# A pipelined patch, attention and feed-forward block: the steady turn's lists in a new order on four engines

### What is the reference?

```python
def forward(x, ...):
    loc = conv(x, pl_w, pl_b, stride=16)
    loc = dwconv(gelu(loc), pl_dw, pl_pw, pl_pwb)            # layer L
    g = gelu(conv(wavelet_packet(x), pg_w1, pg_b1))
    g = gelu(dwconv(g, pg_dw, pg_pw, pg_pwb))                # layer G
    glob = conv(g, pg_w2, pg_b2)                             # layer W2
    h = (1.0 - gate) * loc + gate * glob
    h = relu(dwconv(h, f1_dw, f1_pw, f1_pwb))                # layer F1
    h = relu(dwconv(h, f2_dw, f2_pw, f2_pwb))                # layer F2
    h = dwconv(loc + h, f3_dw, f3_pw, f3_pwb)                # layer F3
    ...                                                      # layer norm, class token
h = concatenate([forward(x, ...), txt])                      # 32 x 325 x 192
h = h + attention(layernorm(h))                              # q, k, v by two-layer MLPs; span 64
n = rmsnorm(layernorm(h)) * g_in
up, gate = split(round127(n) @ ternary(w_in).T)
y = rmsnorm(silu(gate) * up) * g_out
out = h + round127(y) @ ternary(w_out).T
```

### What was edited?

Only the function `turn` is laid anew, on TensorE, VectorE, ScalarE and GpSimd; every call is still made once in a turn. On TensorE a wait and the `keep_busy` behind it in the drain are put into a function `first_busy`, with the same instructions. Calls that no turn from 5 to 15 makes (under `first`, `late` and `LEFT`) are moved as well. The core of the diff:

```diff
 # ScalarE, from the embedding's output on
                 if on[1]:
                     embed_out(it - 1, EMB_BB)
                     ...
-                    products(it - 1, G_, range(0, 1))
+                    rounded_tokens(it - 6, 4)
                     mlp_out(it - 4, U_Q1, hq, 'qb1', ACT.Gelu, 0)
+                    products(it - 1, G_, range(0, 1))
                     products(it - 1, G_, range(1, 2))
-                    products(it - 1, G_, range(2, 3))
-                    products(it - 1, G_, range(3, 4))
-                    rounded_tokens(it - 6, 4)
-                    products(it - 1, G_, range(4, 5))
-                    mlp_out(it - 4, U_Q1, hq, 'qb1', ACT.Gelu, 1)
-                    products(it - 1, G_, range(5, 6))
+                    mean_square(it - 6, 3, par)
                     products(it - 3, F3_, range(0, 1))
+                    mlp_out(it - 4, U_Q1, hq, 'qb1', ACT.Gelu, 1)
                     mlp_out(it - 4, U_Q1, hq, 'qb1', ACT.Gelu, 2)
+                    gate_tanh(it - 6, 4, par)
                     products(it - 3, F3_, range(1, 2))
+                    products(it - 1, G_, range(5, 6))
+                    mlp_out(it - 4, U_K1, hk, 'kb1', ACT.Gelu, 0)
                     products(it - 3, F3_, range(2, 3))
-                    gate_tanh(it - 6, 4, par)
 ...
 # VectorE
                     taps(it - 3, F3_, 0)
-                    hidden_round(4, it - 6, 3, par)
                     taps(it - 3, F3_, 1)
+                    taps(it - 3, F3_, 2)
                     gated(it - 6, 4)
+                    hidden_round(1, it - 6, 3, par)
 ...
                     input_bn(it - 3, range(3, 6))
-                    hidden_round(2, it - 5, 1, odd)
-                    input_stats(it - 3)
-                    taps(it - 2, F2_, 0)
-                    hidden_round(3, it - 5, 1, odd)
-                    hidden_round(4, it - 5, 1, odd)
                     gated(it - 5, 2)
                     lifted(it - 5, 2)
+                    taps(it - 2, F2_, 0)
                     taps(it - 2, F2_, 1)
+                    input_stats(it - 3)
                     taps(it - 2, F2_, 2)
 ...
 # TensorE
-                    rounded_hidden_transposes(it - 6, 1)
                     mixed_values(it - 5, 2)
-                    ffn_out(it - 6, 1)
+                    rounded_hidden_transposes(it - 6, 1)
                     embed_chunk(it - 1, EMB_BB, range(0, 2))
-                    rounded_token_transposes(it - 6, 3)
+                    ffn_out(it - 6, 1)
                     embed_chunk(it - 1, EMB_BB, range(2, 4))
-                    ffn_in(it - 6, 3)
+                    rounded_token_transposes(it - 6, 3)
                     transposes(it - 4, 0)
+                    ffn_in(it - 6, 3)
                     layer_W2(it - 2)
-                    rounded_hidden_transposes(it - 6, 2)
                     transposes(it - 4, 1)
+                    transposes(it - 4, 2)
+                    rounded_hidden_transposes(it - 6, 2)
                     embed_chunk(it - 1, EMB_BB, range(4, 6))
                     ffn_out(it - 6, 2)
-                    transposes(it - 4, 2)
 ...
 # GpSimd
                     sum_products(it - 3, F2_, 3)
-                    output_center(it - 5)
                     sum_products(it - 3, F2_, 4)
                     hidden_scale(it - 6, 3)
+                    output_center(it - 5)
+                    output_gain(it - 5)
                     hidden_root(it - 6, 3)
-                    output_gain(it - 5)
                     output_add(it - 5, odd)
                     sum_products(it - 3, F3_, 0)
+                    biased_tokens(it - 4)
                     hidden_scale(it - 6, 4)
 ...
```

More of the change, by code:

```diff
@@ L868, in turn @@
                     rounded_token_transposes(it - 6, 2)
+                if on[2]:
+                    if first(it - 2):
+                        query_key_weights()
                 if on[5]:
@@ L921, in turn @@
                     mlp_wide(it - 4, 'kw1', U_K1, xT)
+                if on[2]:
+                    if first(it - 2):
+                        weight_totals()
                 if on[1]:
@@ L1424, in turn @@
                 if on[6]:
-                    round_tokens(it - 6, par, 2)
+                    gate_tanh(it - 6, 1, par)
                 if on[2]:
-                    products(it - 2, L_, range(3, 4))
-                    products(it - 2, L_, range(4, 5))
+                    products(it - 2, L_, range(6, 7))
                 if on[6]:
-                    gate_tanh(it - 6, 1, par)
+                    round_tokens(it - 6, par, 3)
+                    if it - 6 in LEFT:
+                        round_hidden(it - 6, 5)
                 if on[2]:
@@ L1450, in turn @@
                 if on[3]:
[L1451 removed]
+                    products(it - 3, F2_, range(6, 7))
                 if on[6]:
                     rounded_tokens(it - 6, 2)
[L1454 removed]
                 if on[3]:
+                    products(it - 3, F2_, range(2, 3))
+                    products(it - 3, F2_, range(1, 2))
+                    products(it - 3, F2_, range(4, 5))
+                    products(it - 3, F2_, range(7, 8))
                     products(it - 3, F2_, range(3, 4))
[L1457 to L1458 removed]
                 if on[6]:
                     gate_tanh(it - 6, 2, par)
+                    round_hidden(it - 6, 1)
                 if on[3]:
[L1462 removed]
+                    products(it - 3, F2_, range(5, 6))
                 if on[5]:
@@ L1465, in turn @@
                 if on[2]:
[L1466 to L1470, removed]
                     glob_out(it - 2)
+                if on[5]:
+                    mixed_values_out(it - 5, 2)
                 if on[6]:
@@ L1474, in turn @@
                     mean_square(it - 6, 2, par)
+                    if it - 6 in LEFT:
+                        round_tokens(it - 6, par, 5)
                 if on[3]:
-                    products(it - 3, F2_, range(7, 8))
+                    products(it - 3, F2_, range(8, 9))
+                if on[2]:
+                    if first(it - 2):
+                        weight_sums()
                 if on[4]:
@@ L1480, in turn @@
                     rounded_tokens(it - 6, 3)
[L1481 to L1484, removed]
+                    if it - 6 in LEFT:
+                        rounded_tokens(it - 6, 5)
                 if on[4]:
                     input_norm(it - 4, 1)
+                    transposed(it - 4, 0)
                 if on[6]:
@@ L1500, in turn @@
                     transposed(it - 4, 1)
+                if on[6]:
+                    round_tokens(it - 6, par, 4)
+                if on[4]:
+                    transposed(it - 4, 2)
                 if on[5]:
@@ L1586, in turn @@
                         gate_tanh(it - 6, 5, par)
+                if on[1]:
+                    products(it - 1, G_, range(8, 9))
+                if on[4]:
+                    mlp_out(it - 4, U_V1, hv, 'vb1', ACT.Gelu, 2)
+                if on[1]:
+                    embed_out(it - 1, EMB_GA)
+                if on[2]:
+                    products(it - 2, F1_, range(0, 1))
+                    products(it - 2, F1_, range(1, 2))
+                    products(it - 2, F1_, range(5, 6))
+                if on[4]:
+                    keys_out(it - 4, 0)
+                if on[2]:
+                    products(it - 2, F1_, range(6, 7))
+                    products(it - 2, F1_, range(2, 3))
+                    products(it - 2, F1_, range(3, 4))
+                if on[5]:
+                    round_tokens(it - 5, odd, 0)
+                if on[6]:
+                    if it - 6 in LEFT:
+                        rounded_hidden(it - 6, 4)
                 if on[4]:
                     keys_out(it - 4, 1)
-                if on[2]:
-                    products(it - 2, F1_, range(2, 3))
+                if on[5]:
+                    round_tokens(it - 5, odd, 1)
                 if on[6]:
@@ L1593, in turn @@
                 if on[5]:
[L1594 to L1598, removed]
+                    rounded_tokens(it - 5, 0)
                 if on[2]:
-                    products(it - 2, F1_, range(3, 4))
                     products(it - 2, F1_, range(4, 5))
+                    products(it - 2, F1_, range(7, 8))
+                    products(it - 2, F1_, range(8, 9))
                 if on[6]:
@@ L2655, in turn @@
                     taps(it - 2, L_, 2)
+                if on[6]:
+                    if it - 6 in LEFT:
+                        hidden_round(0, it - 6, 5, par)
+                    hidden_round(0, it - 6, 3, par)
+                if on[5]:
+                    if late(it - 5):
+                        late_output(it - 5, odd, 0)
+                if on[2]:
                     taps(it - 2, L_, 3)
+                    taps(it - 2, L_, 4)
                 if on[6]:
-                    hidden_round(0, it - 6, 3, par)
+                    if it - 6 in LEFT:
```

(232 more changed lines are left out.)

314 lines of the change are left out of this document (87 added, 227 removed).

### What did one profiled run look like?

One profiled execution on the slowest core, in us unless ns is written; L12 is line 12 of the kernel. 1 busy time (PEld: TensorE's weight loads), 2 busy tenths in 40 slices (PEclk: granted clock), 3 DMA queues, 4 the chain that ended last, 5 costly groups with the idle time before them and its releaser, 6 DMA issues.

```text
span 1127.3 us, 19101 instructions
## 1 busy us (share of the span) xinstructions
PE 1034.4 (92%) x5643; PEld 702.2 (62%) x5694; DVE 978.2 (87%) x2859; ACT 879.5 (78%) x2167; POOL 789.7 (70%) x919
## 2 busy tenths in 40 slices
PE   5886999999999999999999999999999999887965
PEld 4664776666757576766667575767676676453622
DVE  0679767999989898999999898989999999788686
ACT  3546758797989888897979798888979886866545
POOL 4346375878788787878787887878787887665334
PEclk9988899999999999999999999999999999999979
DMA  8111000101001010101010010101010000000000
GB/s 347 51 44 43 1 27 27 50 5 48 24 19 53 10 62 10 61 10 58 5 65 6 20 51 10 62 10 61 10 62 1 24 9 17 12 21 13 16 13 23
DMA packets 23686, 41.14 MB, mean 36 GB/s; under 512 B 3648, under 2 KB 20384, under 8 KB 21280
## 3 DMA queue, kind: packets, MB, share of 16 engines
q1 hardware_dynamic: 23584, 39.93, 10.4%
HBM read 31.02 MB, written 7.99 MB: 35 GB/s over the span
## 4 chain that ended last, share of the span: by engine, by line
DVE 37%; PE 23%; ACT 21%; issue 8%; POOL 8%; DMA 2%; SPq 0%; DVEq 0%; POOLq 0%; ACTq 0%
DVE bank L2278 8%; PE bank L575 6%; ACT xh L1312 3%; PE bank L607 3%; ACT y_sb L1321 3%; ACT early L1298 3%; DVE y_f L2561 2%; DVE ya L2541 2%; DVE st_a L2336 2%; DVE bank L2268 2%; PE bank L609 2%; PE bank L618 2%; PE bank L617 2%; ACT prod L1298 2%; ACT sq_f L1375 2%
## 5 line engine op out<-in xcount | busy, mean ns | idle before, releaser
L2278 DVE SCALAR_TENSOR_TENSOR bank<-padA,c_col,bank 128x406 f32<-128x406 f32 x560 | 358.4, 640 | 8.8
L575 PE MATMUL bank<-x_sb,w_emb 128*128 128x392 f32 x576 | 218.6, 508 | 4.6 <-ACT padB L1239 1.8
L1298 ACT ACTIVATE prod<-padB,c_col 128x196 f32<-128x196 f32 x432 | 176.1, 452 | 20.2 <-DVE padB L2290 15.0
L575 PEld LDWEIGHTS bank<-x_sb,w_emb 128*128 128x128 f32 x576 | 100.9, 192 | 61.5 <-issue 10.1
L1298 ACT ACTIVATE early<-padB,c_col 128x196 f32<-128x196 f32 x288 | 118.4, 448 | 5.2 <-POOL accB L3578 5.1
L3544 POOL TENSOR_TENSOR yg<-y_f,c_gout 128x512 f32<-128x512 f32 (+2 forms) x73 | 92.8, 1272 | 38.8 <-DVE y_f L2561 38.8
L553 PE MATMUL bank<-accA,w_sq 128*128 128x196 f32 x256 | 67.7, 346 | 14.3 <-POOL accB L3578 11.2
L3560 POOL TENSOR_TENSOR prod<-prod 128x392 f32<-128x392 f32 x48 | 49.0, 1022 | 41.3 <-ACT prod L1298 41.3
L2541 DVE SCALAR_TENSOR_TENSOR ya<-th,bank 128x512 f32<-128x512 f32 (+2 forms) x73 | 49.7, 680 | 25.7 <-ACT th L1370 25.6
L724 PE MATMUL bank<-w_in,xq 128*128 128x512 bf16 (+2 forms) x252 | 66.5, 380 | 5.7 <-ACT xq L1364 3.1
L3563 POOL TENSOR_TENSOR prod<-prod 128x392 f32<-128x392 f32 x48 | 48.8, 1016 | 32.3 <-ACT prod L1298 32.3
(11 more groups left out here) (320 smaller groups left out, 2985.3 us busy)
## 6 DMA issues: line engine op xcount, KB each, us to landing
x_sb<-xt SPq DMA_DIRECT2D x16, 1176.0 KB, 5.3
out<-o_sb SPq DMA_DIRECT2D x64, 96.0 KB, 1.9
w_sq<-squares SPq DMA_DIRECT2D x1, 3840.0 KB, 15.8
h_sb<-txt SPq DMA_DIRECT2D x32, 51.8 KB
out<-o_sb SPq DMA_DIRECT2D x32, 48.0 KB, 2.0
h_sb<-txt SPq DMA_DIRECT2D x32, 44.2 KB
w_in<-win SPq DMA_DIRECT2D x1, 1024.0 KB, 17.8
h<-h SPq DMA_DIRECT2D x16, 48.0 KB, 1.9
```

Of the source, the lines that this page charges most:

```text
L575: done = mm(pE[:, 0:2 * N_PATCH], w_emb[:, k, m, :], x_sb[:, k, :], start=k == 0, stop=k == KC - 1)
L1298: made = go(grid(prod[ACC[s] ^ 1][:, k, :]), tap_view(padB[min(s, 2)], SIDE, k), ACT.Copy, scale=tapcol(s, 1, k))
L2278: v.scalar_tensor_tensor(grid(acc if k == TAPS - 1 else run), tap_view(pad, ROWS_A, k), tapcol(s, 0, k), grid(run), ALU.mult, ALU.add).the ...
```

### What were the times without the change?

| what | value |
|---|---|
| median of three runs | 1128.59 us |
| profiled execution, its own time | 1129.06 us |
| its span in the trace | 1127.3 us |
| TensorE matmul busy | 1034.4 us, 92% |
| VectorE busy | 978.2 us, 87% |
| ScalarE busy | 879.5 us, 78% |
| GpSimd busy | 789.7 us, 70% |
| granted TensorE clock, mean | 0.979 of full speed |

### What was expected?

The prediction took VectorE as nearest to its limit in a chain interlocked over three engines. Half of its 1.8 us tanh wait, 0.9 us over eleven turns, gives 10 us: 1128.6 becomes 1118 us, range 1105 to 1133.

### Faster or slower?

Run time went up by 2.7%.

The kernel after takes 1158.86 us, the median of four runs from 1157.04 to 1160.25, against 1128.09 us for the kernel before in the same runs. The ratio is 1.0274, with an interval from 1.0254 to 1.0294: 31 us slower.

What follows compares the result with a forecast made beforehand.

Steps and rivals of the forecast that it cites:

- The work stays, so only waits can go: Steady turns 5 to 15: calls only exchange places, every engine's work stays, so the change can only remove waits.
- two waits that could shrink: VectorE's waits in a steady turn: 1.8 us for a tanh, 0.7 us for a matmul; clearing both gives 27 us.
- VectorE is nearest to its limit: Steady turn of 61.8 us: VectorE waits in only two places; without both a turn would take 59.3 us.
- the tanh of the feed-forward's tile 4: ScalarE's six tap products move behind this tanh, about 2.2 us leave, which could clear VectorE's 1.8 us wait.
- 0.9 were assumed: Half of VectorE's 1.8 us tanh wait saved each turn; eleven turns give 10 us.
- The opposing case that was named: VectorE finishes input statistics late, delaying GpSimd and ScalarE's normalizations; 0.9 us lost a turn, 1139 us; slower had chance 0.24.

### Why was the prediction wrong?

The forecast was 1118 us, 10 us faster, and the kernel takes 1158.9 us, 31 us slower and far outside the range of 1105 to 1133 us.

**The main cause.** The new lists let GpSimd and VectorE finish the attention's output too late, and its way back to VectorE, with the turn grown from 61.8 to 64.8 us, became the chain that sets a turn. On VectorE the output's statistics moved behind the last taps of the depthwise layer F2. On GpSimd the centring that needs them moved behind F2's last sum (0.6 us) and a feed-forward scale (1.3 us). In the kernel after, the two arrive within 0.6 us of each other, the statistics at 500.11 us and GpSimd at 500.69 us. Moving VectorE's statistics alone back gave 1158.6 us (those of the input moved with those of the output), moving the centring alone 1162.5 us, and both together 1142.6 us: 16 of the 31 us. In turns it is 64.8, 64.5 (with some of 66.4 at a lowered clock) and 63.1 us. Two gates in parallel give next to nothing back until both are open.

**The smaller causes.** ScalarE's new list takes the nine taps of a layer in a shuffled order, and tap 3, which lets GpSimd begin, came fifth to eighth instead of fourth. With the taps ascending in the same places the kernel took 1151.4 us, 7.5 us less. A feed-forward root now stands between the output's gain and its add; with the add directly behind the gain the kernel took 1155.6 us, 3 us less by the medians, with intervals that overlap, while a turn in the trace was 0.6 us shorter. With all of these undone the kernel took 1135.8 us, so 23 of the 31 us are traced to them. The last 8 us, 0.6 us a turn, stay open. In that kernel VectorE waited 26.0 us in 500 us, 5.9 us more than in the kernel before, mainly for GpSimd's root (12.8 us) and for TensorE's scores (9.3 us); no run tests whether that is the rest.

**Step by step.**

- "The work stays, so only waits can go" was half of the truth. Waits can also come, and they did: VectorE's went from 20.1 to 33.3 us in 500 us, with new ones for the joined tile (9.4 us), for TensorE's scores (8.1 us) and for GpSimd's root (4.6 us). This is the step that failed: the sum counted two waits that could shrink, and no new ones.
- "VectorE is nearest to its limit" was read from its short waits, and they were short, but that was no ground for a forecast. GpSimd was the least busy of the four engines, 70% before and 68% after, and its list was not followed through the exchange. What mattered was how late each of its results could come: the add of the output's tail ended 26.0 us after ScalarE's first copy of that output before, and 29.25 us after it now, and the turn grew by 3.0 us. The page "Perfetto Trace Analysis" of the Trainium skill (section "Identifying the Most-Contended Engine") advises to find the bottleneck engine by its occupancy, the time it spends executing, which puts GpSimd behind VectorE and ScalarE here. In this case the measurement differs: of the two moves that had to be undone together, one was on GpSimd, the least occupied of these three (68%), and one on VectorE (86%).
- That VectorE would wait less for the tanh of the feed-forward's tile 4 was right: this wait fell from 1.81 to 1.10 us, 0.7 us where 0.9 were assumed. The wait for the feed-forward output's matmul, 0.7 us a turn, went too. Both gains were real, and the turn grew all the same.
- The opposing case that was named, VectorE's late input statistics with 0.9 us lost a turn and 1139 us, had the right kind of mechanism and a third of the size, and it left out the output's statistics and GpSimd's order. The input's statistics were late: ready 2.7 us after ScalarE's first copy of the attention's output before (538.25 less 535.60), and 6.9 us after it now (490.90 less 484.00). ScalarE waits 8.3 us in 500 us for GpSimd's centring of the input, where the kernel before has no such wait. GpSimd itself did not wait for them, as it came to them at 491.07 us; with the taps ascending it came earlier and waited 0.7 us a turn. Moving the input's and the output's statistics earlier on VectorE alone changed nothing, and no run moved the input's alone, so their share of the 31 us stays open.

An engine keeps its list's order whatever is ready further down. The trace shows it where the centring alone was moved: GpSimd sat idle for 1.39 us before it, though the sums that F2's last one needs were done. The page "Perfetto Trace Analysis" of the Trainium skill (section "Per-engine timelines") says the same: "ACT/DVE/GPSIMD are strict FIFO"; the trace agrees. It also explains the strangest run: the whole GpSimd list of before, put beside the new lists of the other three, took 1231.0 us, with 5.9 to 7.5 us of waiting in each turn for a mean square that the new ScalarE list makes later. And with GpSimd's centring and root alone moved to their new places the kernel before took 1167.3 us, since VectorE's old list asked for the root 4.8 us before it came. A list is good or bad only beside the others.

### What carries over to other kernels?

For a software pipeline with a fixed list on each engine, don't price a reordering by the waits that it may remove. For each value that crosses from one turn to the next, take its time from a fixed mark of the turn and its reader's slack, and ask what the new lists put ahead of its makers on every engine, the idle ones too. If two makers are late together, undo both before judging either; and never read an engine's part in a joint reordering from a run that swaps its whole list.

### What did the runs show of the hardware?

TensorE's granted clock can fall for some microseconds in the middle of a steady turn. With GpSimd's centring and root at their new places in the kernel before, the same four embedding matmuls took 1.51 us in one turn and 2.61 us in another (the chain of waits):

```profile
514.34 1.51 PE bank L575 x4
...
579.25 2.61 PE bank L575 x4
```

Ahead of the slow ones TensorE had waited 0.63 and then 2.67 us for ScalarE's query outputs (TensorE's timeline):

```profile
572.10 0.77 PE L617 MATMUL bank<-xT,w_sq 128*64 128x325 f32 x4 [0.63 <-ACT hq L1254]
...
577.68 0.81 PE L607 MATMUL bank<-xT,w_sq 128*128 128x325 f32 x2 [2.67 <-ACT hq L1254]
```

The granted clock was 1.00 from 500 to 575 us, 0.50 from 580 to 582 us, and 1.00 again from 585 to 640 us. That is the lower of the two levels, 1.2 instead of 2.4 GHz. The same wait of 2.7 us stands in each of the eight turns from 300 to 800 us, and in six of them these four matmuls took 1.51 us; so the wait alone doesn't say when the clock falls. The turn with the 2.61 us took 66.5 us, the turns at the full clock 64.9 us. With GpSimd's whole old list beside the new ones, with turns of 71.3 us, the granted clock was 0.95 to 0.98 of full speed in every stretch of 100 us between 200 and 1000 us; in the kernels before and after it was 1.00 there. So a part of the time of the slowest runs is the clock, and not the order itself. In the steady turns of the change itself it plays no part.
